# Attention and feed-forward block on one core: the order of the first batch and of the steady iteration is rearranged

### What is the reference?

```python
qkv = x @ Wqkv + bqkv                                  # (16, 512, 768)
att = einsum('bhqd,bhkd->bhqk', q, k) * scale          # 16 heads of 16
att = softmax(where(causal, att, -inf))
x = layernorm(x + einsum('bhqk,bhkd->bhqd', att, v) @ Wout + bout)

h = silu(tlin(x, w1_w, w1_s)) * tlin(x, w2_w, w2_s)    # 256 -> 1024, gate/up
h = gelu(tlin(h, h1_w, h1_s), approximate=False)       # 1024 -> 1024, "h1"
h = gelu(tlin(h, h2_w, h2_s), approximate=False)       # 1024 -> 1024, "h2"
x = layernorm(x + tlin(h, w3_w, w3_s))                 # 1024 -> 256
```

### What does the change do?

No step is added or removed. The text of `ORDER` and of `HEAD_ORDER` is rearranged, and `FIRST_ORDER` grows from four steps to a list that runs into the middle of iteration 1. With the order, the PSUM bank of each step (`ring_banks`) follows, and so do the counts that `qk_before`, `gated_before` and `normed_before` derive from the list.

- In `ORDER`, `qk:0:3` (the last group's projection) moves from behind `ffn_out` and the first two exponentials of group 1 into the middle of the `h2` matmuls, some 40 steps ahead of `gu:-1:0:0`. `stack:0:3` follows it soon. `max:0:2:3:0` and `x1_turn:-1:0` now stand ahead of `ffn_out:-2:1:0`, and `den_turn:0` moves from ahead of `h1:-1:1:5:0` to just before `qk:1:2` at the list's end.
- In `HEAD_ORDER`, the exponentials of batch 0's groups 2 and 3 stand ahead of batch 1's first maximum (`max:1:0:3:0`), which stood in front of `exp:0:3:0`. `weights:0:8` to `weights:0:10` are later, among and behind the exponentials of group 3. The head ends later in batch 1's work.
- `weight_flag:0` stood in iteration 1 behind table steps only; now it stands behind `x1_turn:-1:1` and two exponentials, while `x1_turn:0:1` leaves the head. The Exp, Gelu and Exp table steps stay in `FIRST_ORDER`, spread among others.

```diff
 ORDER = """
-h2:-2:1:6:1 h2:-2:1:7:0 h_rest:-2:h2:1:5 neg_split:0:1 ln1:-1 neg_max:0:1 h_act:-2:h2:1:7 h_rest:-2:h2:1:6
-h2:-2:1:7:1 h_rest:-2:h2:1:7 table:0:Exp:2 ffn_out:-2:1:0 x1_turn:-1:0 ffn_out:-2:1:1 exp:0:1:0 exp:0:1:1 qk:0:3
-exp:0:1:2 max:0:2:3:0 exp:0:1:3 max:0:2:3:1 exp:0:1:4 x1_turn:-1:1 exp:0:1:5 max:0:2:3:2 max:0:2:3:3 exp:0:1:6
-exp:0:1:7 gu:-1:0:0 gu:-1:0:1 exp:0:1:8 ffn_hi:-1:0:0 gu:-1:0:2 ffn_hi:-1:0:1 max:0:2:2:0 exp:0:1:9 stack:0:3
...
+h_act:-2:h2:1:5 qk:0:3 h2:-2:1:6:0 ln1:-1 h_rest:-2:h2:1:6 h2:-2:1:6:1 neg_max:0:1 stack:0:3 h_act:-2:h2:1:6
+h_act:-2:h2:1:7 h_rest:-2:h2:1:7 h2:-2:1:7:0 h2:-2:1:7:1 x1_turn:-1:0 max:0:2:3:0 ffn_out:-2:1:0 ffn_out:-2:1:1
+table:0:Exp:2 exp:0:1:0 exp:0:1:1 max:0:2:3:1 x1_turn:-1:1 exp:0:1:2 exp:0:1:3 max:0:2:3:2 exp:0:1:4 max:0:2:3:3
+exp:0:1:5 gu:-1:0:0 exp:0:1:6 gu:-1:0:1 exp:0:1:7 ffn_hi:-1:0:0 gu:-1:0:2 exp:0:1:8 ffn_hi:-1:0:1 max:0:2:2:0
...
-den_turn:0 rec_load:0 h1:-1:1:5:0 h1:-1:1:5:1 neg_max:1:0 h_act:-1:h1:1:5 h1:-1:1:6:0 h1:-1:1:6:1
-h_rest:-1:h1:1:6 h1:-1:1:7:0 h_act:-1:h1:1:6 h1:-1:1:7:1 h_rest:-1:h1:1:7 h_act:-1:h1:1:7 ln2:-1:0 qk:1:2
+h1:-1:1:6:1 neg_max:1:0 h1:-1:1:7:0 h_act:-1:h1:1:6 h_act:-1:h1:1:7 h1:-1:1:7:1 h_rest:-1:h1:1:4
+h_rest:-1:h1:1:5 neg_split:1:0 den_turn:0 h_rest:-1:h1:1:6 ln2:-1:0 qk:1:2 h_rest:-1:h1:1:7
 HEAD_ORDER = """
...
-exp:0:2:10 max:0:3:0:3 neg_split:0:3 qk:1:1 weights:0:9 weights:0:10 weight_test:0:0 neg_max:0:3 max:1:0:3:0
-pv:0:2:1 o_out:0:2 stack:1:1 weight_test:0:1 weight_test:0:2 exp:0:3:0 exp:0:3:1 max:1:0:3:1 exp:0:3:2
-exp:0:3:3 exp:0:3:4 weight_test:0:3 max:1:0:3:2 weight_test:0:4 exp:0:3:5 exp:0:3:6 max:1:0:3:3 pv:0:3:0
...
+exp:0:3:0 exp:0:3:1 o_out:0:2 exp:0:3:2 exp:0:3:3 exp:0:3:4 exp:0:3:5 exp:0:3:6 pv:0:3:0 exp:0:3:7 neg_split:0:3
+exp:0:3:8 weight_test:0:1 exp:0:3:9 exp:0:3:10 weight_test:0:2 weight_test:0:3 weight_test:0:4 weights:0:8
+pv:0:3:1 weight_test:0:5 weight_test:0:6 weights:0:9 o_out:0:3 max:1:0:3:0 max:1:0:3:1 qk:1:1 max:1:0:3:2
...
-stack:1:2 max:1:1:0:0 max:1:1:0:1 max:1:1:0:2 max:1:1:0:3 neg_split:1:1 x1_turn:0:0 neg_max:1:1 x1_turn:0:1
+qk:1:3 exp:1:1:0 max:1:2:3:0 max:1:2:3:1 exp:1:1:1 x1_turn:0:0 exp:1:1:2
 FIRST_ORDER = """
-table:0:Exp:0 table:0:Gelu:1 table:0:Exp:2 weight_flag:0
+x1_turn:-1:1 exp:0:1:3 table:0:Exp:0 exp:0:1:4 table:0:Gelu:1 weight_flag:0 max:0:2:3:2 table:0:Exp:2 gu:-1:0:0
+stack:0:3 exp:0:1:5 exp:0:1:6 gu:-1:0:1 ffn_hi:-1:0:0 gu:-1:0:2 max:0:2:3:3 exp:0:1:7 ffn_hi:-1:0:1 gu:-1:0:3
...
```

More of the change, by code:

```diff
@@ L62 @@
 ORDER = """
[L63 to L67, removed]
@@ L68 @@
-max:0:1:1:3 h2:-2:1:4:0 h_act:-2:h2:1:3 max:0:1:0:0 h_rest:-2:h2:1:3 h2:-2:1:4:1 max:0:1:0:1 h_act:-2:h2:1:4
-h_act:-2:h2:1:5 h_act:-2:h2:1:6 h_rest:-2:h2:1:4 h2:-2:1:5:0 h2:-2:1:5:1 max:0:1:0:2 h2:-2:1:6:0 max:0:1:0:3
-h2:-2:1:6:1 h2:-2:1:7:0 h_rest:-2:h2:1:5 neg_split:0:1 ln1:-1 neg_max:0:1 h_act:-2:h2:1:7 h_rest:-2:h2:1:6
-h2:-2:1:7:1 h_rest:-2:h2:1:7 table:0:Exp:2 ffn_out:-2:1:0 x1_turn:-1:0 ffn_out:-2:1:1 exp:0:1:0 exp:0:1:1 qk:0:3
-exp:0:1:2 max:0:2:3:0 exp:0:1:3 max:0:2:3:1 exp:0:1:4 x1_turn:-1:1 exp:0:1:5 max:0:2:3:2 max:0:2:3:3 exp:0:1:6
@@ L98 @@
-max:1:0:0:2 max:1:0:0:3 h1:-1:1:4:0 h_act:-1:h1:1:4 neg_split:1:0 h_rest:-1:h1:1:4 h_rest:-1:h1:1:5 h1:-1:1:4:1
-den_turn:0 rec_load:0 h1:-1:1:5:0 h1:-1:1:5:1 neg_max:1:0 h_act:-1:h1:1:5 h1:-1:1:6:0 h1:-1:1:6:1
-h_rest:-1:h1:1:6 h1:-1:1:7:0 h_act:-1:h1:1:6 h1:-1:1:7:1 h_rest:-1:h1:1:7 h_act:-1:h1:1:7 ln2:-1:0 qk:1:2
+table:0:Exp:0 y:-1:0:0 stack:0:2 max:0:1:3:0 y:-1:0:1 exp:0:0:0 max:0:1:3:1 y:-1:1:0 h2:-2:1:0:0 max:0:1:3:2
+exp:0:0:1 exp:0:0:2 h2:-2:1:0:1 max:0:1:3:3 exp:0:0:3 exp:0:0:4 y:-1:1:1 max:0:1:2:0 max:0:1:2:1 exp:0:0:5
@@ new lines @@
+exp:0:0:6 h2:-2:1:1:0 h2:-2:1:1:1 exp:0:0:7 exp:0:0:8 h2:-2:1:2:0 exp:0:0:9 max:0:1:2:2 exp:0:0:10 max:0:1:2:3
+pv:0:0:1 max:0:1:1:0 h_rest:-2:h2:1:0 max:0:1:1:1 table:0:Gelu:1 h2:-2:1:2:1 h_act:-2:h2:1:0 o_out:0:0
+h_rest:-2:h2:1:1 h2:-2:1:3:0 h2:-2:1:3:1 h2:-2:1:4:0 ln1_stats:-1 h_rest:-2:h2:1:2 max:0:1:1:2 h2:-2:1:4:1
+h_act:-2:h2:1:1 max:0:1:1:3 max:0:1:0:0 h_act:-2:h2:1:2 h_rest:-2:h2:1:3 h2:-2:1:5:0 load_xT:1 h_act:-2:h2:1:3
+h_act:-2:h2:1:4 max:0:1:0:1 h2:-2:1:5:1 h_rest:-2:h2:1:4 max:0:1:0:2 max:0:1:0:3 h_rest:-2:h2:1:5 neg_split:0:1
@@ new lines @@
+h_act:-2:h2:1:5 qk:0:3 h2:-2:1:6:0 ln1:-1 h_rest:-2:h2:1:6 h2:-2:1:6:1 neg_max:0:1 stack:0:3 h_act:-2:h2:1:6
+h_act:-2:h2:1:7 h_rest:-2:h2:1:7 h2:-2:1:7:0 h2:-2:1:7:1 x1_turn:-1:0 max:0:2:3:0 ffn_out:-2:1:0 ffn_out:-2:1:1
+table:0:Exp:2 exp:0:1:0 exp:0:1:1 max:0:2:3:1 x1_turn:-1:1 exp:0:1:2 exp:0:1:3 max:0:2:3:2 exp:0:1:4 max:0:2:3:3
+exp:0:1:5 gu:-1:0:0 exp:0:1:6 gu:-1:0:1 exp:0:1:7 ffn_hi:-1:0:0 gu:-1:0:2 exp:0:1:8 ffn_hi:-1:0:1 max:0:2:2:0
+gu:-1:0:3 exp:0:1:9 ffn_hi:-1:0:2 gu:-1:0:4 ffn_hi:-1:0:3 gu:-1:0:5 max:0:2:2:1 exp:0:1:10 ffn_hi:-1:0:4
@@ new lines @@
+gu:-1:0:6 gu:-1:0:7 max:0:2:2:2 pv:0:1:1 max:0:2:2:3 h1:-1:0:0:0 h1:-1:0:0:1 ffn_hi:-1:0:5 ffn_hi:-1:0:6
+max:0:2:1:0 h_rest:-1:h1:0:0 h_rest:-1:h1:0:1 max:0:2:1:1 h1:-1:0:1:0 ffn_hi:-1:0:7 h1:-1:0:1:1 h1:-1:0:2:0
+h1:-1:0:2:1 table:0:Gelu:3 h_act:-1:h1:0:0 max:0:2:1:2 h1:-1:0:3:0 max:0:2:1:3 h_act:-1:h1:0:1 max:0:2:0:0
+h_act:-1:h1:0:2 h_rest:-1:h1:0:2 h_act:-1:h1:0:3 h1:-1:0:3:1 h1:-1:0:4:0 max:0:2:0:1 h1:-1:0:4:1 max:0:2:0:2
+h_rest:-1:h1:0:3 max:0:2:0:3 h1:-1:0:5:0 h1:-1:0:5:1 h_act:-1:h1:0:4 h_act:-1:h1:0:5 neg_split:0:2 h1:-1:0:6:0
@@ new lines @@
+h1:-1:0:6:1 h_rest:-1:h1:0:4 h_rest:-1:h1:0:5 h_act:-1:h1:0:6 neg_max:0:2 h_rest:-1:h1:0:6 h_act:-1:h1:0:7
+h1:-1:0:7:0 max:0:3:3:0 h_rest:-1:h1:0:7 table:0:Exp:4 max:0:3:3:1 h1:-1:0:7:1 qk:1:0 max:0:3:3:2 h2:-1:0:0:0
+exp:0:2:0 exp:0:2:1 h2:-1:0:0:1 o_out:0:1 exp:0:2:2 max:0:3:3:3 exp:0:2:3 max:0:3:2:0 h2:-1:0:1:0 exp:0:2:4
+exp:0:2:5 max:0:3:2:1 h2:-1:0:1:1 exp:0:2:6 exp:0:2:7 ln2_stats:-2:1 h2:-1:0:2:0 exp:0:2:8 exp:0:2:9 h2:-1:0:2:1
+exp:0:2:10 max:0:3:2:2 max:0:3:2:3 table:0:Gelu:5 pv:0:2:1 max:0:3:1:0 h_act:-1:h2:0:0 h_rest:-1:h2:0:0
@@ new lines @@
+stack:1:0 max:0:3:1:1 h2:-1:0:3:0 h_act:-1:h2:0:1 o_out:0:2 ln2:-2:1 max:0:3:1:2 h2:-1:0:3:1 h_rest:-1:h2:0:1
+max:0:3:1:3 h2:-1:0:4:0 h_act:-1:h2:0:2 max:0:3:0:0 h_rest:-1:h2:0:2 h_act:-1:h2:0:3 h_act:-1:h2:0:4
+h_rest:-1:h2:0:3 max:0:3:0:1 h2:-1:0:4:1 h_act:-1:h2:0:5 h2:-1:0:5:0 max:0:3:0:2 h_act:-1:h2:0:6
+h_rest:-1:h2:0:4 h2:-1:0:5:1 load_x:0 h2:-1:0:6:0 max:0:3:0:3 h2:-1:0:6:1 neg_split:0:3 h_act:-1:h2:0:7
+h2:-1:0:7:0 h_rest:-1:h2:0:5 h2:-1:0:7:1 neg_max:0:3 h_rest:-1:h2:0:6 h_rest:-1:h2:0:7 qk:1:1 ffn_out:-1:0:0
@@ new lines @@
+table:0:Exp:6 ffn_out:-1:0:1 exp:0:3:0 exp:0:3:1 gu:-1:1:0 exp:0:3:2 gu:-1:1:1 exp:0:3:3 max:1:0:3:0
+ffn_hi:-1:1:0 exp:0:3:4 gu:-1:1:2 ffn_hi:-1:1:1 gu:-1:1:3 max:1:0:3:1 exp:0:3:5 exp:0:3:6 gu:-1:1:4
+ffn_hi:-1:1:2 exp:0:3:7 ffn_hi:-1:1:3 gu:-1:1:5 exp:0:3:8 max:1:0:3:2 ffn_hi:-1:1:4 max:1:0:3:3 gu:-1:1:6
+exp:0:3:9 ffn_hi:-1:1:5 gu:-1:1:7 exp:0:3:10 ffn_hi:-1:1:6 ffn_hi:-1:1:7 v:1:0 pv:0:3:1 max:1:0:2:0 max:1:0:2:1
+o_out:0:3 table:0:Gelu:7 h1:-1:1:0:0 h_act:-1:h1:1:0 v:1:1 den:0 max:1:0:2:2 max:1:0:2:3 h1:-1:1:0:1 h1:-1:1:1:0
@@ new lines @@
+max:1:0:1:0 stack:1:1 h1:-1:1:1:1 max:1:0:1:1 h_rest:-1:h1:1:0 h_act:-1:h1:1:1 h1:-1:1:2:0 h_act:-1:h1:1:2
+max:1:0:1:2 max:1:0:1:3 h_act:-1:h1:1:3 h_rest:-1:h1:1:1 h1:-1:1:2:1 max:1:0:0:0 h1:-1:1:3:0 rec_save:0
+max:1:0:0:1 max:1:0:0:2 h1:-1:1:3:1 v:1:2 h1:-1:1:4:0 h_rest:-1:h1:1:2 h_act:-1:h1:1:4 h_act:-1:h1:1:5
+h_rest:-1:h1:1:3 max:1:0:0:3 h1:-1:1:4:1 rec_load:0 h1:-1:1:5:0 ln2_stats:-1:0 h1:-1:1:5:1 v:1:3 h1:-1:1:6:0
+h1:-1:1:6:1 neg_max:1:0 h1:-1:1:7:0 h_act:-1:h1:1:6 h_act:-1:h1:1:7 h1:-1:1:7:1 h_rest:-1:h1:1:4
@@ L119 @@
-weights:0:8 max:0:3:1:2 pv:0:2:0 max:0:3:1:3 exp:0:2:7 exp:0:2:8 max:0:3:0:0 max:0:3:0:1 exp:0:2:9 max:0:3:0:2
-exp:0:2:10 max:0:3:0:3 neg_split:0:3 qk:1:1 weights:0:9 weights:0:10 weight_test:0:0 neg_max:0:3 max:1:0:3:0
-pv:0:2:1 o_out:0:2 stack:1:1 weight_test:0:1 weight_test:0:2 exp:0:3:0 exp:0:3:1 max:1:0:3:1 exp:0:3:2
-exp:0:3:3 exp:0:3:4 weight_test:0:3 max:1:0:3:2 weight_test:0:4 exp:0:3:5 exp:0:3:6 max:1:0:3:3 pv:0:3:0
-exp:0:3:7 max:1:0:2:0 exp:0:3:8 weight_test:0:5 exp:0:3:9 max:1:0:2:1 exp:0:3:10 pv:0:3:1 weight_test:0:6
@@ L124 @@
[L124 to L128, removed]
@@ L129 @@
-max:1:1:1:0 o_out:1:0 max:1:1:1:1 y:0:0:1 y:0:1:0 y:0:1:1 ln1_stats:0 max:1:1:1:2 max:1:1:1:3 pv:1:0:1 ln1:0
-stack:1:2 max:1:1:0:0 max:1:1:0:1 max:1:1:0:2 max:1:1:0:3 neg_split:1:1 x1_turn:0:0 neg_max:1:1 x1_turn:0:1
+table:0:Exp:0 qk:0:0 qk:0:1 stack:0:0 raw:0:0 qk:0:2 raw:0:1 max:0:0:3:0 max:0:0:3:1 stack:0:1 max:0:0:3:2
+max:0:0:3:3 max:0:0:2:0 max:0:0:2:1 v:0:0 raw:0:2 load_x:0 columns:0 raw:0:3 max:0:0:2:2 max:0:0:2:3 raw:0:4
+qk:0:3 stack:0:2 max:0:0:1:0 max:0:0:1:1 max:0:0:1:2 max:0:0:1:3 weights:0:0 stack:0:3 max:0:0:0:0 max:0:0:0:1
@@ new lines @@
+max:0:0:0:2 weights:0:1 max:0:0:0:3 neg_split:0:0 max:0:1:3:0 max:0:1:3:1 raw:0:5 neg_max:0:0 v:0:1 max:0:1:3:2
+max:0:1:3:3 exp:0:0:0 exp:0:0:1 v:0:2 max:0:1:2:0 max:0:1:2:1 exp:0:0:2 raw:0:6 bias:0 max:0:1:2:2 exp:0:0:3
```

(18 more changed lines are left out.)

14 lines of the change are left out of this document (added).

### What did one profiled run look like?

One profiled execution on the slowest core, in us unless ns is written; L12 is line 12 of the kernel. 1 busy time (PEld: TensorE's weight loads), 2 busy tenths in 40 slices (PEclk: granted clock), 3 DMA queues, 4 the chain that ended last, 5 costly groups with the idle time before them and its releaser, 6 DMA issues.

```text
span 2223.3 us, 52047 instructions
## 1 busy us (share of the span) xinstructions
PE 2142.0 (96%) x16294; PEld 1876.2 (84%) x16294; DVE 1262.2 (57%) x3928; ACT 1323.2 (60%) x2807; POOL 493.0 (22%) x899
## 2 busy tenths in 40 slices
...
DMA packets 95941, 167.71 MB, mean 75 GB/s; under 512 B 19204, under 2 KB 38404, under 8 KB 95672
## 3 DMA queue, kind: packets, MB, share of 16 engines
...
## 4 chain that ended last, share of the span: by engine, by line
PE 87%; DVE 2%; issue 2%; DMA 1%; ACT 1%; SPq 1%; POOL 0%; DVEq 0%; ACTq 0%; POOLq 0%
PE ring L1223 44%; PE ring L1208 10%; PE pM L1098 6%; PE pO L1146 6%; PE pS L1086 6%; PE ring L1236 5%; PE ring L1158 4%; PE ring L1188 2%; PE ring L1178 2%; DMA qk_d<-c 1%; PE ring L1130 1%; ACT c L784 1%; DVE pM L903 0%; PE ring L1197 0%; DVE full_g L942 0%
## 5 line engine op out<-in xcount | busy, mean ns | idle before, releaser
L903 DVE CUSTOM_DVE_ANT_0 pM<-pM,mask 128x512 f32<-128x512 f32 (+3 forms) x1024 | 496.7, 503 | 346.5 <-PE pM L1098 278.1
L1223 PE MATMUL ring<-Yhi,H 128*128 128x256 f32 x1984 | 499.0, 287 | 0.0
L1223 PE MATMUL ring<-Xhi,H 128*128 128x256 f32 x1984 | 494.5, 288 | 0.0
L1223 PE MATMUL ring<-Ylo,H 128*128 128x256 f32 x1984 | 490.6, 282 | 0.0
L1223 PE MATMUL ring<-Xlo,H 128*128 128x256 f32 x1984 | 485.0, 283 | 0.0
L1223 PEld LDWEIGHTS ring<-Yhi,H 128*128 128x128 f32 x1984 | 377.2, 190 | 6.4 <-issue 3.4
L1223 PEld LDWEIGHTS ring<-Xhi,H 128*128 128x128 f32 x1984 | 378.9, 191 | 4.3 <-issue 1.9
L1223 PEld LDWEIGHTS ring<-Ylo,H 128*128 128x128 f32 x1984 | 378.0, 191 | 3.9
L1223 PEld LDWEIGHTS ring<-Xlo,H 128*128 128x128 f32 x1984 | 379.5, 191 | 0.4
L1098 PE MATMUL pM<-Ks,Qs 128*128 128x512 f32 x992 | 321.6, 353 | 26.1 <-DVE mx L903 12.2
L1086 PE MATMUL pS<-Qs,Ks 128*128 128x512 f32 x744 | 253.9, 385 | 17.4 <-ACT probs_a L753 6.8
...
## 6 DMA issues: line engine op xcount, KB each, us to landing
qk_d<-c SPq DMA_DIRECT2D x120, 256.0 KB, 3.4
Qs<-qk_d SPq DMA_DIRECT2D x120, 192.0 KB
Ks<-qk_d SPq DMA_DIRECT2D x120, 192.0 KB
qk_d<-c SPq DMA_DIRECT2D x120, 128.0 KB, 3.1
...
```

What stands on the lines that cost most here:

```text
L903: nc.vector.tensor_tensor_reduce(pM[:, h % 2, 0:n], pM[:, h % 2, 0:n], mask[:, T - n:T], 1.0, NEG, ALU.add, ALU.max, mx[:, t, h:h + 1]).th ...
L1223: mm = nc.tensor.matmul(to, w, x_part, start=(k == 0 and m == 0), stop=(k == KB - 1 and m == 1))
```

### How long did it take before?

| | |
|---|---|
| median of three runs | 2224.75 us (2219.64 to 2226.9) |
| the profiled execution | 2225.03 us, span 2223.3 us, mean granted clock 0.985 |
| TensorE matmul busy | 2142.0 us (96%) |
| TensorE weight load busy | 1876.2 us (84%) |
| ScalarE busy | 1323.2 us (60%) |
| VectorE busy | 1262.2 us (57%) |
| GpSimd busy | 493.0 us (22%) |
| chain that ended last | PE 87%, VectorE 2%, issue 2%, DMA 1%, ScalarE 1%, SPq 1% |

### Did it help?

Run time went down by 1.5%.

The changed kernel takes 2189.6 us (median of four runs, 2188.47 to 2193.49) beside 2225.14 us before: 35.5 us less, a ratio of 0.9846 (95% interval 0.9833 to 0.986).

The account below looks back on a forecast made before the run. The prediction took TensorE to bound the kernel, busy for 276.95 of 280 us, so only gaps could be won. From 2224.75 us it took off 12 (steady iterations) and 15 (head), giving 2198 us, range 2175 to 2219 us.

Parts of the forecast that it names:

- The direction and the bound: Whole kernel: TensorE bounds it, no matmul is removed, only its gaps can be won; faster by over 0.3% at chance 0.84.
- The steady part: Steady iterations: projecting group 3 inside the h2 matmuls ends the first gate/up's wait for the save; 12 us taken.
- a bound of 21 us: Steady iterations: TensorE's idle time, 3.05 us in about two iterations, 1.5 us each, over some 14 iterations.
- gaps hidden in busy records: Steady iterations: such gaps could make the gain more than the 21 us from idle time; no size given.
- the wait for the save: First gate/up: copy to c starts at 818.58 us, save lands at 826.45 us; scores fill part of these 8 us.
- The head: Opening of the kernel: reordered exponentials, maxima and weight pieces gain 15 us in all.
- batch 1's first stack: Head: a 10.0 us wait, mostly covered by batch 0's last exponentials now going first; about 10 us.
- the chain of steps ahead of the branch: Head: maxima, negation and x1 turn ahead of the flag had nothing beside them, now have exponentials; 8 us.
- Its own gap: At the branch in the head: the 5.8 us gap stays.
- the late weight pieces: Head: last weight pieces load later and their tests may hold up maxima, a loss set against the head's gain.
- The rival: Late den_turn opens 1.5 us in each of 14 iterations, weight pieces take back 15 us: 2234 us; slower, chance 0.06.

### Why the kernel became faster, and where the prediction was short

**The main cause.** The gain has two parts that add up: the new iteration list alone took 22.2 us off, and the new head with the new list of the first iteration alone took 13.9 us off. The largest single cause is in the first. Gate/up's product lies over the tile that holds the split projection, so it must wait until that tile is saved to DRAM. Before, the last group's projection stood 11 steps ahead of gate/up (now it is 26, not some 40), and the save landed after gate/up was ready in about every second iteration. The row of TensorE's waits from 380 to 1780 us, and the piece of the chain before behind the save that landed at 826.45 us:

```profile
PE ring L1208 <- DVE full_g L942: 5.3, 6, 1.5
...
826.58 0.49 DVE full_g L942
```

With this wait alone taken out of the kernel before, by giving the product another place and leaving the order as it was, the time fell from 2226.3 to 2213.0 us: 13.3 us beside the 22.2 us that the new iteration list alone is worth (2227.1 to 2204.9 us). The other way round, with the projection put back into the changed kernel the time was 2217.24 us, and without the wait it was 2198.39 us, 17 to 19 us less. The chain of the changed kernel shows the projection's copy and save a whole `ffn_out` earlier, with no `full_g` behind them:

```profile
792.05 0.70 ACT c L797
792.75 0.03 issue
792.77 0.76 DVE c L932
...
795.38 1.05 SPq L532
```

The save now ends up ahead of the negated maxima in the same queue, and that costs next to nothing: 0.4 us in two waits over 1400 us.

**The direction and the bound were right.** The prediction said that TensorE bounds the kernel, that no matmul goes, and that only gaps can be won. It gave 2198 us, a gain of 27 us; 35.5 us were measured, 2189.6 us, well inside its range.

**The steady part was mis-sized.** The prediction took 12 us for it, after a bound of 21 us from TensorE's idle time, 1.5 us in each iteration. Measured are 20.0 us over 13 periods (132.38 to 130.85 us each), and 22.2 us for the new list alone. The prediction named gaps hidden in busy records and put no size on them. They were there. It also read the wait for the save from one iteration and took it for all; in the trace it comes in about every second one, where the periods are 132.3 to 134.7 us long and not 131.7. Two periods of the kernel before, a short and a long one:

```profile
1210.00:1341.70 131.70, 130.96 (x1018) 116.15 (x1017) 76.26 (x244) 81.61 (x175) 29.91 (x55) 1.00 0.29 71
1341.70:1474.90 133.20, 131.10 (x1018) 116.14 (x1017) 76.18 (x244) 81.70 (x175) 30.08 (x55) 1.00 0.29 70
```

and two of the changed kernel:

```profile
1319.20:1450.00 130.80, 130.55 (x1019) 116.24 (x1018) 75.40 (x244) 81.27 (x175) 29.39 (x55) 1.00 0.29 71
1450.00:1580.50 130.50, 130.25 (x1019) 116.10 (x1017) 75.38 (x244) 81.30 (x175) 29.38 (x55) 1.00 0.30 72
```

The same matmuls are busy for 0.4 to 0.85 us less, so idle time alone (0.74 and 2.10 us in the two periods before) is less than what could be won. The Trainium skill, in "Perfetto Trace Analysis", section "Tensor Engine Instruction (MATMUL, LD_WEIGHTS)", says that the end the profiler gives for a matmul is computed and not observed. The windows agree, with 131.0 us of busy time before and 130.4 us after for the same work. And the prediction took little more than half of its bound, with no row for the cut. The new order left almost nothing of the idle time: 0.25 us in each of the two periods shown.

**The moved projection does more than end the wait.** With it put back into the changed kernel and the wait for the save gone as well, the time was 2198.39 us. Between this and 2189.6 us lie 8.8 us by the medians, 7 us by the ratios to the kernel before. The waits that differ are two: for the exponential behind the projection's copy on ScalarE (6.0 us in 11 iterations, 2.7 us in the changed kernel) and for the negation on VectorE (3.7 us, none in the changed kernel). That the projection's 1.72 us of matmuls amid the gelus cover that negation fits this, but no run has tried it apart from the copy.

**It isn't the move alone, either.** Moved by itself in the list of before, the projection gained 5.3 us in one place and lost 71 us in another, where VectorE had to do its low part ahead of the negation, the layer norm and the gelu remainders: TensorE then waited 2.09 and 1.08 us in an iteration and ran at a granted clock of 0.55 for the next 7 us. Nor is it the rest of the new list (scores and the turn of x1 ahead of `ffn_out`, the layer norm behind the projection) alone: with the projection at its old place and no wait for the save, an iteration takes 131.48 us in the new list and 131.40 us in the old one. The two together give 130.85 us; which of the other steps makes the place good stays open.

**The head was right in size, not in its parts.** The prediction took 15 us, about 10 for batch 1's first stack and 8 for the chain of steps ahead of the branch. The new head alone gave 13.9 us. But the stack's part is about half of its forecast: with its wait put back, 7.16 us long, the changed kernel took 2194.45 us, 4.9 us more by the medians and 3.1 us by the ratios. TensorE's waits for masks in the same stretch, 6.7 us in the changed kernel (72 to 94 us), were 2.6 us in that run (72 to 100 us). So it is in part luck that the whole came out at 13.9 us. The other 9 us were not put back by a run, and their causes stay open. The chains show the time at the branch. Before:

```profile
149.83 4.73 issue
154.56 1.19 PE pS L1086 x2
155.75 3.43 PE ring L1158 x4
```

After:

```profile
141.52 4.86 issue
146.38 0.80 PE pM L1111
147.18 1.71 PE ring L1221 x8
```

The branch is passed 8.2 us earlier (154.56 to 146.38 us), the stack's part among them. Its own gap has not changed, as forecast. And the changed kernel has more done by then: five exponentials, two scores and the last group's projection, which before followed the branch and took 3.43 us, twice its 1.72 us in a steady iteration, in a window whose mean granted clock was 0.57; it is 0.83 in the same window now. The slow stretch behind the gap is not gone: there eight matmuls of gate/up take 1.71 us, and eight take 0.96 us later on. What the late weight pieces cost, no run has tried apart. TensorE's waits for maxima, which their tests might have held up, are 11.7 us up to 200 us and were 14.0 us before.

**The rival did not come.** It was that the later division by the softmax sums, on which the next projection's copy and the output projection wait, would open a gap of 1.5 us in each iteration. The chain of the changed kernel goes through that place without one:

```profile
635.27 1.72 PE ring L1171 x4
636.99 0.86 PE ring L1201 x4
```
